# Attention maxima split without a sign flip: the negation moves into a constant row of the keys

## The edit

The parts are now taken from the maxima themselves, and the three constant rows beside the keys hold minus one in place of plus one (a third row of the constant input `fill`). The reductions write the maxima at once in the order that the parts need: a reduction over several heads writes its results four elements apart instead of side by side. The operation that wrote the negatives, once or twice for each group, is gone, and so is the buffer `nm`; the join of the two halves and the split into parts are otherwise as before.

```diff
+MINUS_ONE_PAIR = float(np.array(0xBF80BF80, np.uint32).view(np.float32))
...
-        mx = sb("mx", [P, 2, 2, TILES, GH])
-        nm = sb("nm", [P, GH * TILES])
-        nres = sb("nres", [P, GH * TILES])
+        mx = sb("mx", [P, 2, 2, GH * TILES])
+        mres = sb("mres", [P, GH * TILES])
...
-                        sp.dma_start(arena_k[r0 + m_row:r0 + m_row + 3, 0:used], const(0, 3)).then_inc(filled, 16)
+                        sp.dma_start(arena_k[r0 + m_row:r0 + m_row + 3, 0:used], const(2, 3)).then_inc(filled, 16)
...
                 def maxima(g, b):
                     half, n, side, slot, per, t, masked = PASS1[b]
-                    bank, h0 = p1_bank(n1[0]), side * per_tile + slot
+                    bank = p1_bank(n1[0])
+                    at = ((side * CHUNKS + t // 4) * per_tile + slot) * 4 + t % 4
...
-                    dve.tensor_reduce(mx[:, g % 2, half, t, h0:h0 + per],
+                    dve.tensor_reduce(mx[:, g % 2, half, at:at + 4 * (per - 1) + 1:4],
                                       ps[:, bank, 0:per * n].rearrange("p (h n) -> p h n", h=per), AX, ALU.max).then_inc(p1_free, 1)
...
-                def minus_max(g):
+                def split_max(g):

                     dve.wait_ge(p1_free, n1[0])
-                    m = mx[:, g % 2]
-                    settle(dve.tensor_tensor(m[:, 0, 4:, :], m[:, 0, 4:, :], m[:, 1, 4:, :], ALU.max))
-                    of = GH * TILES // sides
-                    for side in range(sides):
-                        settle(dve.tensor_scalar(nm[:, side * of:side * of + of].rearrange("p (c h t) -> p c h t", c=CHUNKS, h=per_tile),
-                                                 m[:, 0, :, side * per_tile:(side + 1) * per_tile].rearrange("p (c t) h -> p c h t", c=CHUNKS),
-                                                 -1.0, None, ALU.mult))
+                    m, other = (mx[:, g % 2, half].rearrange("p (s c n) -> p s c n", s=sides, c=CHUNKS) for half in range(2))
+                    settle(dve.tensor_tensor(m[:, :, 1], m[:, :, 1], other[:, :, 1], ALU.max))
                     if g:
                         dve.wait_ge(mT_ready, g)
                     part = lambda r: mparts[:, :, r]
-                    nm_view, nres_view = (a[:].rearrange("p (s n) -> p s n", s=sides) for a in (nm, nres))
-                    settle(dve.tensor_copy(part(0), nm_view))
-                    settle(dve.tensor_tensor(nres_view, nm_view, part(0), ALU.subtract))
-                    settle(dve.tensor_copy(part(1), nres_view))
-                    dve.tensor_tensor(part(2), nres_view, part(1), ALU.subtract).then_inc(mp_ready, 1)
+                    m_view, res_view = (a.rearrange("p (s n) -> p s n", s=sides) for a in (mx[:, g % 2, 0], mres[:]))
+                    settle(dve.tensor_copy(part(0), m_view))
+                    settle(dve.tensor_tensor(res_view, m_view, part(0), ALU.subtract))
+                    settle(dve.tensor_copy(part(1), res_view))
+                    dve.tensor_tensor(part(2), res_view, part(1), ALU.subtract).then_inc(mp_ready, 1)
```

More of the change, by code:

```diff
@@ L1662, in dve @@
                 dve.memset(ps[:, ACC, :], 0.0).then_inc(clean, 1)
-                minus_max(0)
+                split_max(0)
                 keep_max(0)
@@ L1673, in dve @@
                                     if b == len(PASS1) - 1:
-                                        minus_max(g + ahead)
+                                        split_max(g + ahead)
                             if 4 * k + place == TURN_MAX and g + 1 < groups:
@@ L1857, in constants @@
             "masks_whole": masks(WHOLE), "masks_half": masks(HALF_ROWS),
-            "fill": np.repeat(np.array([[ONE_PAIR], [0.0]], np.float32), RING, 1),
+            "fill": np.repeat(np.array([[ONE_PAIR], [0.0], [MINUS_ONE_PAIR]], np.float32), RING, 1),
             "adapter": np.repeat(np.arange(N_LORA, dtype=np.float32), RANK).reshape(LR, 1)}
```

## What the kernel has to compute

```python
scores = einsum('bhqd,bhkd->bhqk', Q, K) * scale      # attB adds c_q - c_k
scores = where(causal, scores, -inf)
attn   = softmax(scores, axis=-1)
out    = einsum('bhqk,bhkd->bhqd', attn, V)
```

## The kernel as it stood

| | before |
|---|---|
| time, median of 3 runs | 2009.46 us (2004.87 to 2010.37) |
| the profiled execution's own time | 2009.08 us |
| its span | 2007.4 us |
| PE busy | 1739.9 us (87%) |
| DVE busy | 1369.1 us (68%) |
| ACT busy | 1052.5 us (52%) |
| POOL busy | 243.7 us (12%) |
| mean granted TensorE clock | 0.935 |

### Profiler output for the unedited kernel

The page is one execution under the profiler, slowest core; times in us unless marked ns, Lnnn a source line. Parts: engine busy times, 40 slices in busy tenths (PEclk is TensorE's granted clock), DMA queues, the critical chain, the costliest instruction groups (busy, mean ns, idle before and its releaser), DMA issues. The chain is left out here.

```text
span 2007.4 us, 33013 instructions
## 1 busy us (share of the span) xinstructions
PE 1739.9 (87%) x12196; PEld 957.6 (48%) x12196; DVE 1369.1 (68%) x2953; ACT 1052.5 (52%) x1844; POOL 243.7 (12%) x389
## 2 busy tenths in 40 slices
PE   7888989889998998987777898998999899898777
PEld 5633337534443763436463333753444376343646
DVE  6758835388883648838765883538888464883876
ACT  6443663436666433655444366443666743365544
POOL 0020220000000001235142022000000000113514
PEclk9888999979998997998888899997999999799888
DMA  8036010311100136000113601031110013600010
GB/s 252 29 101 91 2 45 1 102 49 35 35 3 2 45 102 90 2 1 1 32 40 93 102 2 45 1 101 50 35 35 3 2 45 104 89 2 1 1 30 24
DMA packets 60551, 91.52 MB, mean 46 GB/s; under 512 B 12612, under 2 KB 46452, under 8 KB 59636
## 3 DMA queue, kind: packets, MB, share of 16 engines
q1 hardware_dynamic: 60392, 89.42, 18.7%
HBM read 65.04 MB, written 23.56 MB: 44 GB/s over the span
## 5 line engine op out<-in xcount | busy, mean ns | idle before, releaser
L1564 DVE TENSOR_REDUCE mx<-ps 128x1 f32<-128x512 f32 (+4 forms) x1248 | 731.7, 643 | 136.0 <-PE ps L1334 111.5
L1542 ACT ACTIVATE probs<-ps 128x1024 f32<-128x1024 f32 (+3 forms) x640 | 492.0, 824 | 358.4 <-PE ps L1359 258.4
L1328 PE MATMUL ps<-arena_k,arena_q 61*128 61x512 bf16 (+7 forms) x1536 | 420.2, 348 | 24.5 <-DVE mx L1564 16.8
L1359 PE MATMUL ps<-arena_q,arena_k 99*128 99x512 bf16 (+7 forms) x1536 | 343.1, 333 | 17.1 <-DMA arena_q<-mT 7.3
L1392 PE MATMUL ps<-probs,v_aug 128*9 128x512 f32 (+7 forms) x2560 | 273.2, 500 | 12.4 <-ACT u_sb L1530 10.8
L1328 PEld LDWEIGHTS ps<-arena_k,arena_q 96*128 96x128 bf16 (+1 forms) x1536 | 128.0, 99 | 321.3 <-DVE mx L1564 231.9
L1334 PE MATMUL ps<-masks 64*128 64x128 bf16 (+5 forms) x1120 | 191.6, 240 | 0.0
L1359 PEld LDWEIGHTS ps<-arena_q,arena_k 99*128 99x128 bf16 (+1 forms) x1536 | 117.0, 97 | 122.9 <-ACT probs L1542 42.5
L685 ACT ACTIVATE sd<-var 128x1 f32<-128x1 f32 x144 | 29.2, 203 | 241.8 <-DVE var L638 241.6
L1605 DVE RECIPROCAL rec<-ps 128x16 f32<-128x16 f32 x64 | 16.1, 251 | 154.0 <-PE ps L1401 154.0
L1246 POOL TENSOR_SCALAR_AFFINE_SELECT probs<-probs 128x256 f32<-128x256 f32 x160 | 64.9, 410 | 452.8 <-ACT probs L1542 451.5
(11 more groups left out here) (189 smaller groups left out, 2971.4 us busy)
## 6 DMA issues: line engine op xcount, KB each, us to landing
parts_scratch<-arena_q SPq DMA_DIRECT2D x30, 384.0 KB, 4.1
arena_q<-parts_scratch SPq DMA_DIRECT2D x72, 128.0 KB, 8.2
wL_lo<-wlo_scratch SPq DMA_DIRECT2D x4, 2144.0 KB, 7.9
parts_scratch<-attn_tok SPq DMA_DIRECT2D x12, 384.0 KB, 2.6
arena_k<-parts_scratch SPq DMA_DIRECT2D x12, 384.0 KB, 7.4
wA<-in_wA SPq DMA_DIRECT2D x3, 1024.0 KB, 8.3
arena_q<-parts_scratch SPq DMA_DIRECT2D x48, 64.0 KB, 2.8
arena_k<-parts_scratch SPq DMA_DIRECT2D x12, 256.0 KB, 9.0
```

Source lines behind the costliest of these rows:

```text
L1328: mm = pe.matmul(bank[:, h, :], aug_q[r0:r0 + rows1, s, t // 4, slot + h, t % 4 * P:(t % 4 + 1) * P], aug_k[r0:r0 + rows1, s, half, slot + ...
L1359: return pe.matmul(ps[:, bank + a, 0:N], aug_k[r0:r0 + rows2, s, j // 4, slot, j % 4 * P:(j % 4 + 1) * P], aug_q[r0:r0 + rows2, s, c, slot ...
L1542: act.activation(prob(i)[:, :, 0:N], ps[:, b:b + 2, 0:N], ACT.Exp, scale=scale).then_inc(exp_done, 1)
L1564: dve.tensor_reduce(mx[:, g % 2, half, t, h0:h0 + per], ps[:, bank, 0:per * n].rearrange("p (h n) -> p h n", h=per), AX, ALU.max).then_inc ...
```

## A guess before measuring

The prediction took PE (TensorE), 87% busy, to bound the kernel. Of 12.7 us removed from DVE's chain (11.1 us operations, 1.6 us idle), 10 to 11 us would be kept, giving 1999 us, between 1993 and 2006 us.

## Measured

The edit hardly moved the run time (-0.41%).

| | before | after |
|---|---|---|
| time, median of 13 runs each | 2008.13 us (2003.60 to 2011.29) | 2000.64 us (1995.22 to 2003.99) |
| ratio, 95% interval | | 0.9959 (0.9948 to 0.9969) |
| the profiled execution: own time, span | 2009.08 us, 2007.4 us | 1997.93 us, 1996.2 us |
| PE, DVE busy | 1739.9 us, 1369.1 us | 1741.6 us, 1358.6 us |
| mean granted TensorE clock | 0.935 | 0.936 |

The ratio is a gain of 8.2 us, with an interval of 6.2 to 10.4 us. DVE's busy time fell by 10.5 us; PE's work is what it was.

A forecast was written before the change was run, and what follows sets the result against it.

The forecast's parts named there:

- The main cause: At PE's turning of the maxima, 32 groups: nearly all of the removed negation's time should come off PE's 45.7 us wait.
- That the chain counts and VectorE's load doesn't: Ahead of PE's turn: the change acts through PE's wait for DVE's last part; DVE, 68% busy, isn't the limit elsewhere.
- VectorE isn't the limit elsewhere: Outside the wait for the last part: DVE, 68% busy, was said not to limit the kernel.
- That nothing else in the change costs or saves: Reductions and matmuls: nothing of weight added; most reductions write one element, and minus one in a matmul costs nothing.
- The mis-sized term: DVE's chain ahead of the turn: 11.1 us of negation plus 1.6 us idle, 12.7 us together, come out.
- 10 to 11 us of its 12.7 as kept: Whole kernel: of the 12.7 us removed from DVE's chain, 10 to 11 us stay as gain, about 0.5%.
- the ring: PE's waits for maxima in the ring, 16.8 us before: some of the gain is given back; no separate size.
- turns that wait less than they save: PE's turns of the maxima: a few may wait less than they save, giving back some gain; no separate size.
- The mean wait of 1.43 us: PE's 32 waits for the last part: a group's loss of 0.42 or 0.37 us is less than this mean.
- The wait for the DMA of the turned maxima: PE's later wait, 7.3 us in 18 waits: its chain moves forward with the turn, so no gain is lost there.
- The clock as the way to the other side: Mean granted clock falling from 0.935 to 0.925: PE's time grows about 19 us, to some 2017 us; slower: chance 0.05.

## Looking back

### Why the prediction was right, and where its sum was off

The prediction was 1999 us, in a range of 1993 to 2006 us; the kernel takes 2000.64 us, 0.41% less than before (interval 0.31% to 0.52%).

**The main cause.** TensorE works in program order. Once in each of 32 groups of heads it turns (transposes) the three parts of the row maxima, and there it stood still until VectorE had written the last part. The change takes one or two small operations, the negation, out of VectorE's chain ahead of that turn. TensorE's wait for the parts fell from 45.7 to 35.5 us. With the negation alone put back into the chain, the kernel took 2010.08 us (ratio to the kernel before 1.0001, 0.9986 to 1.0016), and the wait was 46.4 us. Most of the gain lies in attB, the second of the three attentions: from its first turn to its last, both batch rows together, the kernel took 402.8 us before, 395.6 after and 403.4 with the negation put back, at a granted clock of 0.97 in all three.

**That the chain counts and VectorE's load doesn't** held. With the same operations placed behind the copy of the turned maxima, VectorE was as busy as before (1368.3 against 1369.1 us), and the kernel took 1998.10 us (ratio 0.9945, 0.9924 to 0.9966). The prediction's words that VectorE isn't the limit elsewhere go too far: TensorE waits for it at other places as well, for 18.1 us in all at one line of the kernel before. With the operations moved that wait was 17.2 us, so the moved work didn't lengthen it.

**That nothing else in the change costs or saves** held as far as the timing resolves it: the kernel with the negation put back has minus one in the keys' rows and the spaced writes of the reductions, and it is as fast as the kernel before, within some 3 us.

**The mis-sized term.** The prediction, priced by the mean of the operation, took 12.7 us out of the chain, 0.42 us a group in attB and 0.37 us in attA and attC. The chain from the join of the two halves to TensorE's turn became shorter by 0.42 us in attB (1.53 to 1.11), as said, but by only 0.23 us in attA and attC (1.63 to 1.40; 1.33 to 1.11 in the first group of each). With 16 groups of each kind that is 10.4 us, not 12.7. The mean of the negation there, 342 ns, wasn't the operation's price: in the first group of attA it took 0.19 us, and in later groups 0.39 us, ending 0.04 us behind the end of a select on GpSimd that had begun just ahead of it. With the negation gone, the cast behind it meets the same select and takes 0.39 us in its turn. The next select, which had held up the second cast (0.27 us), now holds up the last subtraction (0.28 us). With the select taken out, the first cast took 0.18 us and the subtraction 0.19 us. The delay stayed and changed its owner.

The Trainium skill, page "SBUF — State Buffer", section "Who interferes with whom", says that VectorE and GpSimd share a pair of ports, which the one that starts first holds for its whole instruction while the other blocks, and that casts and operations with two inputs in SBUF can be among the blocked. The trace agrees: each delayed operation ended 0.04 us behind the select, and the delays went away with it.

**What was given back.** The prediction took 10 to 11 us of its 12.7 as kept and expected the rest to be lost to the ring, where TensorE waits for block maxima, and to turns that wait less than they save. No loss to the ring is seen: that wait was 16.8 us before, 14.5 us after and 14.7 us with the negation put back, so it doesn't follow the change. The turns with short waits cost nearly nothing: in eight of them the wait was 0.20 us and fell to zero, where the chain saved 0.23 us. The mean wait of 1.43 us, with which the prediction argued, hid them behind six waits of more than 4 us. The wait for the DMA of the turned maxima was 7.3 us before, 8.5 us after and 7.5 us with the operations moved behind the copy, so no loss is shown there either, as the prediction had it. The timed gain is 8.2 us (6.2 to 10.4), and 10.2 us came off the wait for the parts; the timing doesn't resolve whether, or where, some 2 us were given back. The forecast of 10 to 11 us kept lies at or above the upper end of the gain, and the mis-sized term, 2.3 us too large, is as much as it is off. Some of the closeness of 1999 to 2000.64 us is luck: the forecast counted from 2009.46 us for the kernel before, which over 13 runs took 2008.13 us.

**The clock as the way to the other side** didn't come: the mean granted clock was 0.935 before and 0.936 after in the profiled executions, and in attB between turns it was at its full level in both. Over all recorded executions it was 0.935 for the kernel before (17), 0.937 after (13) and 0.935 with the negation put back (12), so if anything it helped. What part of the gain outside attB this is wasn't separated.

### What to carry to other kernels

Price a small operation by whether the next engine waits at the end of its chain, and by the chain's length in the timeline, not by the operation's mean. If an operation's duration differs between stretches with the same shape, look for what it overlaps: the delay beyond its shortest time may belong to that neighbour, and removing the operation can hand the delay to the next one. Work that must be done can often stay, if it moves behind the point where the other engine is released.

### What the runs showed of the hardware

Lengthening a wait of TensorE can cost more than the wait. With the negation done twice, TensorE's wait at attB's turns was 1.24 us in place of 0.82 us, and the kernel was 19.5 us slower than before, while its waits for the parts grew by 10.8 us (45.7 to 56.5). Behind some of these turns the granted clock fell to the lower of its two levels (2.4 and 1.2 GHz; it was 0.50 of full speed from 1.5 to 4.5 us behind one such turn, and 1.00 over the same place before), and a group with such a fall took 30.00 us against 28.76 us without one. Five of twelve such groups had one, so the longer wait doesn't always bring it. The kernel before has a longer wait too, 1.71 us at attB's last turn: there the granted clock was 0.50 from 621 us on in the first batch row, and stayed at 1.00 behind that turn in the second. At 0.82 us of wait (the kernel before) and at 0.40 us (after), the clock stayed at 1.00 from turn to turn in attB's second run:

```profile
1403.00:1574.00 171.00, 158.89 (x1873) 68.58 (x1875) 151.23 (x315) 113.47 (x156) 0.00 (x0) 1.00 0.08 22
```

```profile
1413.00:1592.00 179.00, 165.13 (x1885) 70.94 (x1886) 154.11 (x329) 113.81 (x157) 0.00 (x0) 0.96 0.07 21
```

The first row is the kernel before, the second the one with two negations, each from about attB's second turn to its last (the granted clock is the third number from the end). The Trainium skill, page "TensorE: Matmul & The Clock Gate", section "Part 1: The HAM clock gate (the "warmup" mystery)", says that the gate has two levels and follows how busy TensorE has been; the trace agrees as far as the fall comes with the longer stops and not with the shorter ones.
